# All four attention projections on split float16 operands, and the reciprocals' DMAs issued by ScalarE

**Trace summary.** One profiled execution on the slowest core, in us unless ns is written; L12 is line 12 of the kernel. 1 busy time (PEld: TensorE's weight loads), 2 busy tenths in 40 slices (PEclk: granted clock), 3 DMA queues, 4 the chain that ended last, 5 costly groups with the idle time before them and its releaser, 6 DMA issues.

```text
span 1486.8 us, 33672 instructions
## 1 busy us (share of the span) xinstructions
PE 1304.6 (88%) x12245; PEld 989.7 (67%) x12245; DVE 917.5 (62%) x1571; ACT 695.3 (47%) x1128; POOL 472.0 (32%) x581
## 2 busy tenths in 40 slices
PE   3899999999999999975124999999999999999995
PEld 2455555666656656533013889898888889898884
DVE  1676676777767767744676757476655757476342
ACT  1476766777767777752201433343333433343231
POOL 4133333333333333312101233333333333233322
PEclk9999999999999999986556999999999999999998
DMA  3244444444444444434300223223331323212211
GB/s 99 74 114 119 124 123 135 135 130 133 133 121 136 136 127 122 113 106 132 96 28 22 80 62 90 66 58 90 61 94 31 87 61 93 62 30 34 41 23 22
DMA packets 157545, 131.76 MB, mean 89 GB/s; under 512 B 33792, under 2 KB 144256, under 8 KB 157440
## 3 DMA queue, kind: packets, MB, share of 16 engines
q1 hardware_dynamic: 140928, 108.20, 25.6%
q0 software_dynamic: 15360, 21.31, 8.8%
q10 hardware_dynamic: 1152, 0.79, 0.2%
HBM read 71.64 MB, written 28.97 MB: 68 GB/s over the span
## 4 chain that ended last, share of the span: by engine, by line
PE 44%; DVE 4%; DMA 1%; issue 1%; POOL 0%; ACT 0%; POOLq 0%; DVEq 0%; PEldq 0%
PE ps_g L1298 14%; PE ps_u L1298 14%; PE ps_y L1312 14%; DVE junk L1418 2%; PE ps_z L1282 1%; DMA out_rows<-y,sidx 1%; PE ps_i L1265 1%; DVE hot L1506 1%; DVE cand L1441 0%; DVE inc L1436 0%; DVE wl L1430 0%; PE ps_i L1232 0%; DMA wflat<-wsel 0%; DMA got<-rows,gidx 0%; DMA wall<-wflat 0%
## 5 line engine op out<-in xcount | busy, mean ns | idle before, releaser
L879 DVE TENSOR_REDUCE mx<-ps_s 128x4 f32<-128x1024 f32 x256 | 311.5, 1217 | 145.5 <-PE ps_s L532 144.8
L718 ACT ACTIVATE pT<-ps_k 128x1024 f32<-128x1024 f32 x256 | 260.6, 1018 | 106.3 <-PE ps_k L547 106.2
L1387 ACT ACTIVATE sg<-ps_g 128x512 f32<-128x512 f32 x160 | 95.5, 597 | 402.3 <-PE ps_u L1298 402.3
L1575 DVE SCALAR_TENSOR_TENSOR hs<-ps_u,sg 128x512 f32<-128x512 f32 x160 | 109.5, 688 | 260.7 <-ACT sg L1387 260.7
L1203 POOL DMA_INDIRECT out_rows<-y,sidx x80 | 135.3, 1692 | 419.7 <-DVE y L1561 205.6
L1298 PE MATMUL ps_g<-zh,wh 128*128 128x256 f16 x640 | 174.9, 273 | 5.1 <-issue 2.1
L1312 PE MATMUL ps_y<-wh,hh 128*128 128x256 f16 x640 | 174.5, 273 | 2.8 <-DVE hl L1552 2.8
L1298 PE MATMUL ps_g<-zh,wl 128*128 128x256 f16 x640 | 175.0, 273 | 0.0
L1298 PE MATMUL ps_g<-zl,wh 128*128 128x256 f16 x640 | 174.9, 273 | 0.0
L1298 PE MATMUL ps_u<-zh,wh 128*128 128x256 f16 x640 | 174.6, 273 | 0.0
L1298 PE MATMUL ps_u<-zl,wh 128*128 128x256 f16 x640 | 174.5, 273 | 0.0
(11 more groups left out here) (175 smaller groups left out, 2397.5 us busy)
## 6 DMA issues: line engine op xcount, KB each, us to landing
xt<-in_x SPq DMA_DIRECT2D x32, 256.0 KB, 4.4
cT<-in_ctx SPq DMA_DIRECT2D x32, 256.0 KB, 2.8
qa<-qh SPq DMA_DIRECT2D x128, 64.0 KB, 3.0
ka<-kh SPq DMA_DIRECT2D x128, 64.0 KB, 2.5
xr<-in_x SPq DMA_DIRECT2D x32, 256.0 KB, 2.8
rb<-rinv SPq DMA_DIRECT2D x32, 256.0 KB
out_rows<-x SPq DMA_DIRECT2D x32, 256.0 KB, 2.3
rows<-zr SPq DMA_DIRECT2D x32, 256.0 KB, 2.5
```

Source lines behind the costliest of these rows:

```text
L718: nc.scalar.activation(pT[:, t % NPT, :, :, :].rearrange("p a c q -> p (a c q)"), ps_k[:], ACT.Exp, scale=SM_SCALE / M_SCALE).then_inc(p_d ...
L879: nc.vector.tensor_reduce(mx[:, t // 4, :, :, t % 4].rearrange("p c a -> p a c"), ps_s[:].rearrange("p (a c k) -> p a c k", a=KC, c=TC), A ...
L1387: nc.scalar.activation(sg[m % 2][:], ps_g[m % 2][:].rearrange("p (c q) -> p c q", c=2), ACT.Silu, scale=1.0 / (Z_SCALE * W_SCALE)).then_in ...
L1575: nc.vector.scalar_tensor_tensor(out=hs[m % 2][:], in0=ps_u[m % 2][:].rearrange("p (c q) -> p c q", c=2), scalar=H_SCALE / (Z_SCALE * W_SC ...
```

**Timings so far.**

| | before |
|---|---|
| median of 3 runs | 1494.22 us (1488.73 to 1495.89) |
| the profiled execution's own time | 1488.54 us |
| its span in the trace | 1486.8 us |
| TensorE matmul busy | 1304.6 us (88%) |
| VectorE busy | 917.5 us (62%) |
| ScalarE busy | 695.3 us (47%) |
| GpSimd busy | 472.0 us (32%) |

**Reference program.**

```python
q = split_heads(layernorm(x) @ Wq + bq)
k = split_heads(ctx_1024 @ Wk + bk)
v = split_heads(ctx_1024 @ Wv + bv)
weights = softmax(einsum('bhqd,bhkd->bhqk', q, k) / sqrt(16), axis=-1)
attn = einsum('bhqk,bhkd->bhqd', weights, v)
x = x + tanh(g_xattn) * (merge_heads(attn) @ Wo + bo)
x = x + tanh(g_ffn) * moe_ffn(layernorm(x))     # 8 experts, top 2, capacity 1.25*N/8
```

**Modification.**

- The weights `wq`, `wk`, `wv` and `wo` are split at the start into float16 high and low parts, scaled by 64. The activations (normed x, context, attention output) are split in each step, scaled by 16. Each projection becomes high x high, high x low and low x high: 12 float16 matmuls in place of 4 float32 ones. The scale is taken out where the result is read.
- The high halves of the activations are made by ScalarE (`ch`, `anh`, `zTh`), the low ones by VectorE (`cl`, `zTl`) and GpSimd (`anl`).
- ScalarE issues the sums' reading back, the reciprocals' store and their return, inside its loop over pairs, and the return one step later than the store.
- The context is loaded one step earlier. `x1` has three buffers. The transposes of z stand ahead of the third value product. `va` has the two head groups outside of the token chunks, and its columns of ones hold 1/16.

Declarations and some renamed uses are cut:

```diff
@@ -337,24 +362,20 @@
                     stack(qa[r], 1, ql, q_stack)
-                if active(i, -1):
-
-                    if due(i - 1):
-                        sp.wait_ge(p_mm, uses(i - 1, P_USES, P_V) + 1)
+                if active(i, -2):
+
+                    if due(i):
+                        sp.wait_ge(cl_done, i)
                     alone(sp)
-                    sp.dma_start(cT[:, (r + 1) % NBUF, :, :], token_rows(ctx_t, i + 1, S)).then_inc(c_in[(r + 1) % NBUF], 16)
+                    sp.dma_start(cT[:, (r + 2) % NBUF, :, :], token_rows(ctx_t, i + 2, S)).then_inc(c_in[(r + 2) % NBUF], 16)
                 if active(i, LAG_C + 1):
...
                     sp.wait_ge(den_out, 32 * (b + 1))
-                    if due(b):
-                        sp.wait_ge(rec_done, b)
-                    alone(sp)
-                    sp.dma_start(den[:], rsum.rearrange("(p n) -> p n", p=P)).then_inc(den_in, 16)
                     for j in range(4):
                         p0 = 32 * j + HD
-                        sp.dma_start(u[rr][p0:p0 + HD, 0, :, :], u[rr][p0:p0 + HD, 1, :, :]).then_inc(uc_in, 16)
+                        sp.dma_start(u[rr][p0:p0 + HD, 0, :, :], u[rr][p0:p0 + HD, 1, :, :]).then_inc(uc_in[rr], 16)
                 if active(i, 0):
@@ -381,21 +402,6 @@
                     sp.dma_start(xr[:], token_rows(x, b, D)).then_inc(xr_in, 16)
-                if active(i, LAG_C + 1):
-
-                    b = i - LAG_C - 1
-                    rr, _ = lagged(r, turn, LAG_C + 1)
-                    sp.wait_ge(rec_done, b + 1)
-                    alone(sp)
-                    if due(b):
-                        sp.wait_ge(rb_in, 16 * b)
-                    alone(sp)
-                    sp.dma_start(rinv.rearrange("(p n) -> p n", p=P), rec[:]).then_inc(rec_out, 16)
-                    sp.wait_ge(rec_out, 16 * (b + 1))
-                    alone(sp)
-                    sp.dma_start(rb[:, rr, :, :], rinv.rearrange("(j n) -> j n", j=8).unsqueeze(1)
-                                 .to_broadcast([8, HD, KC * S])).then_inc(rb_in, 16)
-
                 if isinstance(i, int) and B <= i < B + PREP:
@@ -447,12 +453,12 @@
                     b = i - LAG_D
-                    rr, _ = lagged(r, turn, LAG_D)
-
-                    pool.wait_ge(uc_in, 64 * (b + 1))
+                    rr, turn_d = lagged(r, turn, LAG_D)
+
+                    pool.wait_ge(uc_in[rr], 64 * (turn_d + 1))
                     pool.wait_ge(rb_in, 16 * (b + 1))
                     if due(b):
-                        pool.wait_ge(p_mm, uses(i - 1, P_USES, P_O) + 1)
+                        pool.wait_ge(anl_done, b)
                     nc.gpsimd.tensor_tensor(an[:], u[rr][:, 0, :, :], rb[:, rr, :, :], ALU.mult).then_inc(an_done, 1)
@@ -469,6 +475,9 @@
                     nc.gpsimd.tensor_tensor(kl[:], k32[:], kh[:], ALU.subtract).then_inc(kl_done, 1)
+                if active(i, LAG_D):
+                    pool.wait_ge(anh_done, i - LAG_D + 1)
+                    nc.gpsimd.tensor_tensor(anl[:], an[:], anh[:], ALU.subtract).then_inc(anl_done, 1)
                 if active(i, LAG_D):
@@ -496,6 +505,10 @@
             pe.wait_ge(const_in, N_CONST)
+
+            def terms(high, low, act_high, act_low):
+
+                return ((high, act_high), (high, act_low), (low, act_high))
@@ -583,12 +596,14 @@
-                        pe.wait_ge(c_in[r], 16 * (turn + 1))
+                        pe.wait_ge(cl_done, i + 1)
                         free(p_out, P_USES, P_K)
...
                             for c in range(KC):
-                                last = nc.tensor.matmul(ps_p[:, m * S:(m + 1) * S], wk_sb[:, c, m * P:(m + 1) * P],
-                                                        cT[:, r, c, :], start=(c == 0), stop=(c == KC - 1))
+                                for n, (w, v) in enumerate(terms(wkh, wkl, ch[r], cl[r])):
+                                    last = nc.tensor.matmul(ps_p[:, m * S:(m + 1) * S], w[:, c, m * P:(m + 1) * P],
+                                                            v[:, c, :], start=(c == 0 and n == 0),
+                                                            stop=(c == KC - 1 and n == 2))
                         last.then_inc(p_mm, 1)
@@ -602,8 +617,10 @@
                             for kc in range(KC):
-                                last = nc.tensor.matmul(ps_p[:, c * D:(c + 1) * D], cT[:, rB, kc, c * P:(c + 1) * P],
-                                                        wv_sb[:, kc, :], start=(kc == 0), stop=(kc == KC - 1))
+                                for n, (v, w) in enumerate(terms(ch[rB], cl[rB], wvh, wvl)):
+                                    last = nc.tensor.matmul(ps_p[:, c * D:(c + 1) * D], v[:, kc, c * P:(c + 1) * P],
+                                                            w[:, kc, :], start=(kc == 0 and n == 0),
+                                                            stop=(kc == KC - 1 and n == 2))
                         last.then_inc(p_mm, 1)
@@ -621,27 +638,33 @@
-                        pe.wait_ge(an_done, bD + 1)
+                        pe.wait_ge(anl_done, bD + 1)
                         free(p_out, P_USES, P_O)
...
                             for kc in range(KC):
-                                last = nc.tensor.matmul(ps_p[:, c * D:(c + 1) * D], an[:, kc, c * P:(c + 1) * P],
-                                                        wo_sb[:, kc, :], start=(kc == 0), stop=(kc == KC - 1))
+                                for n, (v, w) in enumerate(terms(anh, anl, woh, wol)):
+                                    last = nc.tensor.matmul(ps_p[:, c * D:(c + 1) * D], v[:, kc, c * P:(c + 1) * P],
+                                                            w[:, kc, :], start=(kc == 0 and n == 0),
+                                                            stop=(kc == KC - 1 and n == 2))
                         last.then_inc(p_mm, 1)
-                    if t == 6 and active(i, LAG_C):
-                        p_v(2, bC, rC)
                     if t == 6 and active(i, -1):
...
                         transposes(z).then_inc(x_mm, 1)
+                    if t == 6 and active(i, LAG_C):
+                        p_v(2, bC, rC)
                     if t == 7 and active(i, -1):
+                        if not due(i + 1):
+                            pe.wait_ge(split_low, 4)
                         pe.wait_ge(x_out, uses(i, X_USES, X_Z) + 1)
...
                             for c in range(KC):
-                                last = nc.tensor.matmul(ps_p[:, m * S:(m + 1) * S], wq_sb[:, c, m * P:(m + 1) * P],
-                                                        zT[:, c, :], start=(c == 0), stop=(c == KC - 1))
+                                for n, (w, v) in enumerate(terms(wqh, wql, zTh, zTl)):
+                                    last = nc.tensor.matmul(ps_p[:, m * S:(m + 1) * S], w[:, c, m * P:(m + 1) * P],
+                                                            v[:, c, :], start=(c == 0 and n == 0),
+                                                            stop=(c == KC - 1 and n == 2))
                         last.then_inc(p_mm, 1)
@@ -650,6 +673,8 @@
             nc.scalar.activation(g_tanh[:], g_raw[:], ACT.Tanh).then_inc(gate_ready, 1)
+            for high, full in ((wqh, wq_sb), (wkh, wk_sb), (wvh, wv_sb), (woh, wo_sb)):
+                nc.scalar.activation(high[:], full[:], ACT.Copy, scale=PW_SCALE).then_inc(split_high, 1)
             act.wait_ge(const_dve, DVE_CONSTS)
@@ -717,6 +742,24 @@
                                              ACT.Exp, scale=SM_SCALE / M_SCALE).then_inc(p_done, 1)
+                    if t == 0 and active(i, LAG_C + 2):
+                        b = i - LAG_C - 2
+                        rr, _ = lagged(r, turn, LAG_C + 2)
+                        act.wait_ge(rec_out, 16 * (b + 1))
+                        nc.scalar.dma_start(rb[:, rr, :, :], rinv.rearrange("(j n) -> j n", j=8).unsqueeze(1)
+                                            .to_broadcast([8, HD, KC * S])).then_inc(rb_in, 16)
+                    if t == 4 and active(i, LAG_C + 1):
+                        b = i - LAG_C - 1
+                        act.wait_ge(den_out, 32 * (b + 1))
+                        if due(b):
+                            act.wait_ge(rec_done, b)
+                        nc.scalar.dma_start(den[:], rsum.rearrange("(p n) -> p n", p=P)).then_inc(den_in, 16)
+                    if t == 7 and active(i, LAG_C + 1):
+                        b = i - LAG_C - 1
+                        act.wait_ge(rec_done, b + 1)
+                        if due(b):
+                            act.wait_ge(rb_in, 16 * b)
+                        nc.scalar.dma_start(rinv.rearrange("(p n) -> p n", p=P), rec[:]).then_inc(rec_out, 16)
                     if t == 1 and active(i, LAG_B + 1):
@@ -745,16 +788,30 @@
                                        ps_v[half][:].rearrange("p (g q) -> p g q", g=2)).then_inc(u_done, 1)
```

(111 more changed lines are left out.)

**Forecast.** The prediction took TensorE to bound the attention stage: 1494 - 32 x (2.4 - 0.7) + 4 gives about 1444 us, from projection savings, a longer wait and weight splitting, 8 times in 10 between 1418 and 1470 us.

**After the run.** The edit saved 2.9% of the run time.

| | before | changed |
|---|---|---|
| median of 4 runs | 1494.9 us (1488.73 to 1495.89) | 1449.14 us (1448.6 to 1454.38) |
| ratio, 95% interval | | 0.971 (0.9675 to 0.9745) |
| span of the profiled execution | 1486.8 us | 1447.8 us |
| TensorE busy | 1304.6 us (88%) | 1249.8 us (86%) |
| VectorE busy | 917.5 us (62%) | 955.9 us (66%) |

A forecast was written before the change was run, and what follows sets the result against it.

The forecast's parts named there:

- the shorter projections: Attention stage, TensorE: each projection falls from 1.90 us to 1.25 to 1.38 us; four save 2.1 to 2.6 us a step.
- 32 x (2.4 - 0.7): Attention stage: 2.4 us of TensorE's projection work saved, less 0.7 us more waiting at the query projection, over 32 batches.
- The wait for x1: Before the query projection: most of TensorE's wait there, 2.6 us over seven steps; its x1 store part would go.
- The query projection's wait: TensorE waits while VectorE makes the low half of z: near 1 us a step, about 0.7 more than before.
- ScalarE's new waits: Waits for the context, sums, reciprocals and attention output sit behind exponentials and should mostly be met; no size given.
- The start: Splitting the weights at the kernel's start adds some 4 us.
- The slower side: ScalarE, held for the DMA round trip, delays exponentials and key scores: 3.2 us a step, about 1520 us; slower: chance 0.06.

**Why the prediction was right in the time and wrong in the cause.**

The prediction was 1444 us, within 1418 to 1470 us; 1449.14 us was measured. That it came so near is partly luck: it put too much on the shorter projections and next to nothing on the loop that the same change opened, and the two errors made up for each other.

**The main cause.** The kernel before had two bounds of nearly the same length: TensorE's work, 18.9 us a step, and a loop through SyncE's queue, the store of x1, the next x1 and the query projection, which made the average step 19.62 us. With float32 projections kept and only the schedule changed (three x1 buffers, the three DMAs on ScalarE, the transposes earlier, the layout of `va`) the kernel took 1463.8 us against 1492.2 us: 28 us, about two thirds of the gain. In that kernel x1 waits for no store, TensorE does not wait for x1 (19.3 us before), and its step is its work, 18.9 us. The split of the projections added the last 15 us, down to 1449 us. The split alone, without the schedule, took 1516.1 us against 1491.6 us, 24.5 us slower. So opening the loop is the main cause, and it is the condition under which the split gains at all. With the split in, undoing either part of the schedule loses 28 to 29 us: one x1 buffer, which closes the loop again, gave 1478.2 us, and the DMAs back on SyncE 1477.2 us, where x1 did not wait but TensorE waited 18.0 us for the stacked keys. TensorE's time over the 30 steps from the second query projection to the last, in the traces:

| | busy, us | idle, us | sum, us |
|---|---|---|---|
| before | 555.7 | 33.0 | 588.8 |
| schedule alone | 550.8 | 10.7 | 561.5 |
| schedule and split | 499.9 | 43.8 | 543.6 |
| split alone | 532.7 | 74.6 | 607.3 |

**The step that failed** is the term "32 x (2.4 - 0.7)": 2.4 us of TensorE's work saved in each of 32 steps, less 0.7 us for a longer wait, 54 us in all as long as TensorE stays the bound. TensorE did not stay the bound. Its saving was nearly as forecast: the four projections of a step took 1.92, 1.93, 1.93 and 1.90 us before and take 1.40 to 1.49 us now, 2.0 us less (estimated 2.1 to 2.6); a float16 matmul of 256 columns started every 0.109 us. But beside the open schedule this was worth 15 us: of the 51 us of work that the split took from TensorE over the 30 steps, 33 came back as waits. With the schedule alone TensorE was busy for 99.8 of 100 us (300 to 400 us), with the split for 93.1. Leaving out another 1.74 us of TensorE's work a step, with two products in place of three, brought only 15 us of the 56. VectorE and ScalarE, at 82 and 81 of 100 us and in a fixed order, now hand over late: of TensorE's waits from 40 to 620 us, 44.0 us in all, 19.6 are for the low half of z, 13.2 for exponentials and 4.6 for row maxima.

**The wait for x1** was read too small. The prediction took 2.6 us over seven steps from 280 to 420 us, and so expected next to nothing from its loss. Over the stage it was 19.3 us, with five steps of 20.2 to 21.8 us between 104 and 207 us. And a small wait beside a full TensorE did not show that a second bound stood right behind: in the kernel before x1 waited 0.24 us in a step of 19.20 us, of which TensorE worked 18.93.

**The DMAs' move** had no term in the sum; the prediction only asked what it would cost ScalarE. In the changed kernel it was worth 28 us, which is what putting them back on SyncE cost. SyncE had stood 44.3 us in all (40 to 620 us) before the change for the reciprocals to reach HBM, with the stores and stackings of the next step behind it; in the changed kernel it has no such wait. The Trainium skill, Trainium Kernel Development and Optimization, section Key Constraints, says that DMAs issued from different engines share the same 16 DMA engines, and that issuing from several saves only the sequencer's issue time. The trace agrees for the transfers: the reciprocals' store landed 2.0 us after its issue from SyncE and 2.5 us from ScalarE, no sooner. What the move saved was more than issue time, though: besides the issues of 0.35, 0.35 and 0.67 us a step it took from SyncE the waiting in order for the reciprocals' store, 44.3 us in 28 waits, 1.6 us each.

**The query projection's wait** was forecast at near 1 us a step for the low half of z; it is 0.73 us in the steps near 300 us, 19.6 us in all from 40 to 620 us. It is not on the path in the way that was meant: with the query projection taking the high half alone, without that wait, the kernel took 1445.0 us, 4 us less, which is within the noise, where the waits would have allowed some 20.

**ScalarE's new waits** were said to be mostly met. They are, but its added work is felt: key scores waited 13.2 us for exponentials from 40 to 620 us, against 3.3 us before.

**The start** was forecast at 4 us; the second query projection starts 3.7 us later.

**The slower side** was put down to ScalarE holding up exponentials. The runs showed another way to it: the split without the new schedule took 1516 us. There the loop through SyncE is still closed, TensorE waited 56.4 us in all for the low half of z behind x1, and in most steps the granted clock was down: 13 steps at 0.92 took 20.39 us each, two at 1.00 took 19.57, no more than the 19.62 before.

What stays open: which part of the schedule opens the loop when the projections are float32 was not tried, nor the order of the transposes or the layout of `va` by itself, nor which hand-over between VectorE, ScalarE and TensorE to shorten now.

**What to carry to other kernels.**

A busy engine at 98% is not proof that it is the only bound: follow a short, regular wait back around the step, through the issuing queue too, and look at each joint whether the next piece of work was waiting for the one before. If it was all the way round, there is a second bound, and less work on the busy engine can gain nothing until the loop is opened, by another buffer or by taking a round trip out of an in-order queue; here it even lost 24.5 us. Read a wait over the whole stage, not over its calmest stretch.

**What the hardware showed.**

- A queue of DMAs is work for the engine that issues it. On SyncE one issue took 0.35 to 0.68 us, and in the step of the kernel before its entries from the stacking of q to the x1 store filled most of 11.6 us (309.95 to 321.53), though the store alone landed in 2.3 us.
- A wait can go with a loss beyond its length. With the split alone TensorE idled 2.02 us before the query projection, and behind it the granted clock was 0.57 for 4 us, near the 1.2 GHz level; over 40 to 640 us it was 0.93, against 0.99 in the changed kernel's attention stage (40 to 580 us). TensorE's work in a step was 16.9 us in two steps at a clock of 1.00 and 18.3 us in the 13 behind them at 0.92. It did not follow each time: behind an idle time of 2.08 us at 356.04 the clock stayed at 1.00.
- Float16 matmuls of 256 columns started 0.109 us apart at a granted clock of 1.00 (303.76 to 303.87 and on), and a float32 one took 1.92/4 = 0.48 us. Three float16 products thus replace one float32 one at 0.35 us, with the step to the next work counted in. The Trainium skill, TensorE: Matmul & The Clock Gate, section "Wait — 56ns, not 53.3ns?", gives for each matmul the time of its columns at 2.4 GHz and about 2.5 ns more, by which I estimate 109.2 ns for 256 columns; the trace agrees, with 109 ns.
